# First batch: where the low halves of the shared weights are made, and the order from y to the first up product

### What does this kernel compute?

```python
x = x + tanh(g_xattn) * ssm(ctx, layernorm(x))     # selective scan, 16 states, z = layernorm(x)
x = x + tanh(g_ffn) * ffn(layernorm(x))
# ssm: u = silu(conv(in_proj(ctx))); per state n:
#   state = state * exp(delta * A[:, n]) + delta * u * B[n];  y += state * C[n]
#   y = (y + D * u) * silu(z)
# ffn, for each of 4 batches of 512 rows (512 wide, fp32):
output = (silu(x @ Ws1) * (x @ Wsg)) @ Ws2          # shared expert
for e in range(7):                                  # routed experts, top 3 weights w_e
    output = output + (silu(x @ W1[e]) * (x @ Wg[e])) @ W2[e] * w_e
```

### What does the change do?

The twelve subtractions that make the low halves of the shared expert's weights leave VectorE, where one stood behind the scans of each of states 2 to 13. GpSimd does them once the last scan is done, in front of its other work, with the two powers (the reciprocal roots for x2) between them. SyncE no longer stores a split tile behind each load of a B row; the stores of the shared step and the loads of the first routed expert's matrices come behind the loads of the next batch's rows. On VectorE, y, x1 and the statistics are now made tile by tile, and mean, variance, root and x2 by halves of two tiles. The first up product does its x_hi passes first, for which it waits for x_hi whole and for the first of its banks to be read, and then its x_lo passes.

```diff
@@ SyncE, batch 0
             for n in range(RING, DS):
                 load_b(0, n)
-                q = n - 4
-                if 0 <= q < 3 * T:
-                    store_part(q // T, 0, q % T)
-                    if q % T == T - 1:
-                        load_matrix(q // T, ("W1", "Wg", "W2")[q // T], *((w1h, w1l), (wgh, wgl), (w2h, w2l))[q // T], 1, 0)
             load_x_rows(0)
...
             load_xin(1)
             load_x(1)
+            for w in range(3):
+                load_matrix(w, ("W1", "Wg", "W2")[w], *((w1h, w1l), (wgh, wgl), (w2h, w2l))[w], 1, 0)
+                for j in range(T):
+                    store_part(w, 0, j)
             store_up(1, (0, 1, 2))
@@ TensorE
+            def first_up():
+
+                weights_ready(0, 0, 0)
+                pe.wait_ge(xh_ready, T)
+                pe.wait_ge(col_read, 1)
+                for k in range(T):
+                    three_passes(ps_h1[0][:], [half(0, 0, low)[:, k, :] for low in (0, 1)], [x_hi[:, k, :]],
+                                 ((0, 0), (1, 0)), k == 0, False)
+                pe.wait_ge(col_read, T // 2)
+                for k in range(T):
+                    mm = pe.matmul(ps_h1[0][:], half(0, 0, 0)[:, k, :], x_lo[:, k, :], start=False, stop=k == T - 1)
+                mm.then_inc(h1_done, 1)
...
-                    up(step, j)
+                    if j or some(step):
+                        up(step, j)
+                    else:
+                        first_up()
...
-                pe.wait_ge(col_read, T // 2 * (b + 1))
+                if some(b):
+                    pe.wait_ge(col_read, T // 2 * (b + 1))
@@ VectorE
-            def first_low(w, j):
-
-                hi, lo = ((w1h, w1l), (wgh, wgl), (w2h, w2l))[w]
-                raw = w_raw[w][:, :, j * P:(j + 1) * P] if w < 2 else w_raw[w][:, j]
-                dve.wait_ge(hi, j + 1)
-                dve.tensor_tensor(half(w, j, 1), raw, half(w, j, 0).bitcast(F32), ALU.subtract).then_inc(lo, 1)
...
+            def first_mean_and_var(h):
+
+                two = slice(2 * h, 2 * h + 2)
+                dve.wait_ge(x2stat, 2 * h + 2)
+                dve.memset(pause[:], 0.0)
+                for i in (2 * h, 2 * h + 1):
+                    last = dve.bn_aggr(mv[:, i, :], bn[:, i, :])
+                last.then_inc(mv_done, 1)
+                dve.wait_ge(mv_done, 2 + h)
+                dve.tensor_scalar(var_eps[:, two], mv[:, two, 1], EPS, None, ALU.add).then_inc(first_var, 1)
+
+            def first_x2(h):
+
+                dve.wait_ge(first_rstd, h + 1)
+                for i in (2 * h, 2 * h + 1):
+                    dve.tensor_scalar(st[0][:, i, :], x1[:, i, :], mv[:, i, 0:1], rstd[:, i:i + 1],
+                                      ALU.subtract, ALU.mult).then_inc(x2_ready, 1)
...
-                if 0 <= n - 2 < 3 * T:
-                    first_low((n - 2) // T, (n - 2) % T)
-            first_make_y()
-            residual(0, range(T))
-            mean_and_var(0, x2stat, x2var)
-            make_x2(0)
+            for h in range(2):
+                for i in (2 * h, 2 * h + 1):
+                    first_make_y(i)
+                    residual(0, (i,))
+                first_mean_and_var(h)
+            for h in range(2):
+                first_x2(h)
@@ GpSimd
+            def first_power(h):
+                two = slice(2 * h, 2 * h + 2)
+                pool.wait_ge(first_var, h + 1)
+                pool.tensor_tensor(rstd[:, two], var_eps[:, two], minus_half[:, two], ALU.pow).then_inc(first_rstd, 1)
+
+            def first_low(w, tiles):
+
+                hi, lo = ((w1h, w1l), (wgh, wgl), (w2h, w2l))[w]
+                for j in tiles:
+                    raw = w_raw[w][:, :, j * P:(j + 1) * P] if w < 2 else w_raw[w][:, j]
+                    pool.wait_ge(hi, j + 1)
+                    pool.tensor_tensor(half(w, j, 1), raw, half(w, j, 0).bitcast(F32), ALU.subtract).then_inc(lo, 1)
...
             power(zvar, zrstd, 0)
-            power(x2var, x2rstd, 0)
+            pool.wait_ge(scan_done, 2 * DS)
+            first_low(0, range(T))
+            first_low(1, (0, 1))
+            first_power(0)
+            first_low(1, (2,))
+            first_power(1)
+            first_low(1, (3,))
+            first_low(2, range(T))
             batch(0, 1)
```

More of the change, by code:

```diff
@@ L186, in gated_block @@
         x2rstd = sem("x2rstd")
+        first_var = sem("first_var")
+        first_rstd = sem("first_rstd")
         x2_ready = sem("x2_ready")
@@ L1123, in mean_and_var @@
                 last.then_inc(mv_done, 1)
-                dve.wait_ge(mv_done, 2 * m + (1 if stat_done is zstat else 2))
+                before = 1 if some(m) else 0
+                dve.wait_ge(mv_done, 2 * m + before + (1 if stat_done is zstat else 2))
                 dve.tensor_scalar(var_eps[:], mv[:, :, 1], EPS, None, ALU.add).then_inc(var_done, 1)
@@ L1220, in slot, with first_make_y @@
                     (bmul if r % 2 == 0 else scan)(m, n, r // 2)
[L1222 to L1227, removed]
+            def first_mean_and_var(h):
[12 more added lines that the diff above has]
+                                      ALU.subtract, ALU.mult).then_inc(x2_ready, 1)
+            def first_make_y(i):
+                dve.wait_ge(*taken(0, front_place(0, f"z{i}")))
+                dve.wait_ge(first_sum, T * (DS - 1) + i + 1)
+                dve.scalar_tensor_tensor(out=y_rows[:, i, :], in0=first_y[i][:], scalar=tgx,
+                                         in1=z2[:, i, :], op0=ALU.mult, op1=ALU.mult).then_inc(y_ready, 1)
             def make_y(m, tiles):
@@ L1247, in make_x2 @@
             def make_x2(m):
-                dve.wait_ge(x2rstd, m + 1)
+                dve.wait_ge(x2rstd, m)
                 for i in range(T):
@@ L1462, in power @@
             def power(sem_var, sem_rstd, m):
-                pool.wait_ge(sem_var, m + 1)
+                pool.wait_ge(sem_var, m + 1 if sem_var is zvar else m)
                 pool.tensor_tensor(rstd[:], var_eps[:], minus_half[:], ALU.pow).then_inc(sem_rstd, 1)
+            def first_power(h):
[8 more added lines that the diff above has]
+                    pool.tensor_tensor(half(w, j, 1), raw, half(w, j, 0).bitcast(F32), ALU.subtract).then_inc(lo, 1)
             def split_up(step, j):
```

### What does the profiler show before the change?

The page is one execution under the profiler, slowest core; times in us unless marked ns, Lnnn a source line. Parts: engine busy times, 40 slices in busy tenths (PEclk is TensorE's granted clock), DMA queues, the critical chain, the costliest instruction groups (busy, mean ns, idle before and its releaser), DMA issues.

```text
span 1389.2 us, 17937 instructions
## 1 busy us (share of the span) xinstructions
PE 1332.7 (96%) x6178; PEld 1050.0 (76%) x6178; DVE 969.5 (70%) x1116; ACT 627.2 (45%) x1024; POOL 413.8 (30%) x224
## 2 busy tenths in 40 slices
PE   7798799999999999999999999999999999999999
PEld 4454477787777787888888877888888888888887
DVE  5899867799999776689888775689888733111111
ACT  6787466765565346543543246543443222111111
POOL 0000045688898511123332120123332111111111
PEclk9899999999999999999999999999999999999999
DMA  6244426866677754554565654554565555555552
GB/s 226 84 151 159 167 92 224 298 231 235 221 268 265 284 201 162 194 168 148 187 205 192 260 197 159 189 184 142 174 203 197 200 201 192 194 182 181 181 182 90
DMA packets 90797, 266.43 MB, mean 192 GB/s; under 512 B 11473, under 2 KB 11601, under 8 KB 90337
## 3 DMA queue, kind: packets, MB, share of 16 engines
q1 hardware_dynamic: 85408, 258.26, 53.9%
q10 hardware_dynamic: 5312, 7.16, 1.5%
HBM read 207.58 MB, written 57.80 MB: 191 GB/s over the span
## 4 chain that ended last, share of the span: by engine, by line
PE 77%; DVE 14%; issue 4%; ACT 3%; DMA 0%; POOL 0%; ACTq 0%; DVEq 0%
PE ps_hg L483 23%; PE ps_h L483 21%; PE ps_y L483 16%; PE ps_y L640 8%; DVE st L1203 7%; PE ps_mid L560 6%; DVE y_rows L1209 2%; DVE st L1194 1%; PE ps_mid L524 1%; ACT dA L851 1%; DVE u L1106 1%; DVE u L1094 1%; PE ps_h L552 1%; PE ps_mid L539 0%; DMA in_w<-in_in_wT_dram 0%
## 5 line engine op out<-in xcount | busy, mean ns | idle before, releaser
L1474 POOL TENSOR_TENSOR h_lo<-h_tmp,h_hi 128x512 fp32r<-128x512 f32 x128 | 256.9, 2007 | 726.7 <-ACT h_hi L926 664.6
L483 PE MATMUL ps_h<-x_hi,w_split 128*128 128x512 f32 x1024 | 347.0, 400 | 2.4 <-DVE x_lo L1262 1.8
L483 PE MATMUL ps_hg<-x_hi,wg_split 128*128 128x512 f32 x1024 | 345.1, 398 | 0.8 <-DVE h_tmp L1333 0.8
L1203 DVE TENSOR_TENSOR_SCAN st<-dA,st 128x1024 f32<-128x1024 f32 x128 | 306.0, 2400 | 0.0
L1333 DVE TENSOR_TENSOR h_tmp<-h_tmp,ps_hg 128x512 f32<-128x512 f32 x128 | 88.1, 688 | 297.4 <-PE ps_hg L483 293.8
L483 PE MATMUL ps_y<-w_split,h_hi 128*128 128x512 f32 x1024 | 255.0, 396 | 0.2 <-ACT h_hi L926 0.2
L926 ACT ACTIVATE h_hi<-h_tmp 128x512 fp32r<-128x512 f32 x128 | 80.6, 630 | 343.3 <-DVE h_tmp L1333 343.3
L483 PEld LDWEIGHTS ps_h<-x_hi,w_split 128*128 128x128 f32 x1024 | 193.0, 188 | 42.9 <-DVE x_lo L1262 2.1
L483 PEld LDWEIGHTS ps_hg<-x_hi,wg_split 128*128 128x128 f32 x1024 | 192.4, 188 | 40.7 <-issue 1.2
L483 PEld LDWEIGHTS ps_y<-w_split,h_hi 128*128 128x128 f32 x1024 | 187.9, 188 | 38.0 <-ACT h_hi L926 0.6
L920 ACT ACTIVATE h_tmp<-ps_h 128x512 f32<-128x512 f32 x128 | 76.2, 595 | 288.8 <-PE ps_h L483 288.8
(11 more groups left out here) (147 smaller groups left out, 1101.9 us busy)
## 6 DMA issues: line engine op xcount, KB each, us to landing
w_split<-split_scratch SPq DMA_DIRECT2D x192, 512.0 KB, 4.9
wg_split<-split_scratch SPq DMA_DIRECT2D x96, 512.0 KB, 4.4
split_scratch<-w_split SPq DMA_DIRECT2D x64, 512.0 KB, 3.9
b_all<-xd_scratch SPq DMA_DIRECT2D x64, 256.0 KB, 4.1
split_scratch<-wg_split SPq DMA_DIRECT2D x32, 512.0 KB, 3.1
w_raw<-in_W_dram SPq DMA_DIRECT2D x14, 1024.0 KB, 7.9
wg_raw<-in_Wg_dram SPq DMA_DIRECT2D x7, 1024.0 KB, 9.2
dA<-in_x_dram SPq DMA_DIRECT2D x4, 1024.0 KB, 8.0
```

The lines of the kernel that those rows point to most:

```text
L483: mm = pe.matmul(out_, lhs[a], rhs[c], start=first and q == 0, stop=last and q == len(sides) - 1)
L1203: dve.tensor_tensor_scan(flat[1], flat[0], flat[1], 0.0, ALU.mult, ALU.add).then_inc(scan_done, 1)
L1474: pool.tensor_tensor(h_lo[:, j, :], h_tmp[j % 2][:], h_hi[:, j, :].bitcast(F32), ALU.subtract).then_inc(hl_ready, 1)
```

### What were the times without the change?

| what | value |
|---|---|
| median of 3 runs | 1389.78 us (1389.37 to 1391.2) |
| the profiled execution's own time | 1390.95 us |
| span of its trace | 1389.2 us |
| granted TensorE clock, mean | 0.994 |
| TensorE (PE) busy | 96% |
| VectorE (DVE) busy | 70% |
| ScalarE (ACT) busy | 45% |
| GpSimd (POOL) busy | 30% |

### Faster or slower?

Run time stayed within half a per cent, down by 0.35%.

The kernel got faster, but by little more than half of the forecast: 1385.78 us (median of 7, 1382.22 to 1386.8) against 1390.73 us for the kernel before (median of 7). The ratio is 0.9965, with an interval of 0.9956 to 0.9974. The profiled execution took 1382.22 us with a span of 1380.2 us, 9.0 us less than the span of before. It is the quickest of the seven; two of them took 1382.2 and 1382.7 us at a mean granted clock of 0.994, the other five 1385.1 to 1386.8 us at 0.990 or 0.991. So its trace has to be read with care, and a second trace of the same kernel, of an execution at 0.991, stands among the experiments. The kernel before has two groups of times too: four of its seven took 1390.7 to 1391.6 us and three 1389.4 to 1389.8 us, and its profiled execution (1390.95 us) is of the longer ones.

A forecast was written before the change was run, and what follows sets the result against it. VectorE was taken to set the pace in batch 0's scans, TensorE to be busy nearly throughout from the first up product; 7.0 + 0.6 + 0.7 + 0.2 = 8.5 us won gave 1381.3 us, 8 times in 10 between 1379 and 1385 us.

The forecast's parts named there:

- the largest term: Batch 0's scan part, where VectorE sets the pace: twelve low halves leave the chain, 7.0 us won.
- The scans: Batch 0's scans: twelve low halves leave VectorE's chain, 7.0 us won; TensorE and ScalarE keep up with 6.65 us a state.
- y to x2: Behind the last scan: VectorE's work unchanged in sum, first root hidden behind the second half's work; 0.6 us won.
- x2 comes some 3 us late: Before the first root: risk if GpSimd's six subtractions take 2 us each instead of 1.29 us.
- x_hi first: First up product: TensorE starts about 0.7 us before the last x_lo.
- The clock: First up product, at half clock (0.50) behind idle time: that stretch may shorten with the idle time, counted as 0.2 us.
- Stores and loads gathering behind the scan: Behind the scan: Wg's first high half may wait a few us for its load, mostly hidden by queued products.

### Why was the prediction partly right?

The forecast was 1381.3 us, between 1379 and 1385, and faster than before; measured were 1385.78 us against 1390.73 us. The direction and the largest term held. The median lies 0.8 us outside the range, and the gain was 4.95 us where 8.5 us (against 1389.78 us) had been forecast. The main cause of the measured gain is that the twelve subtractions left VectorE's chain of scans: from the start of state 2 to the end of the last scan it is 93.00 us against 100.23 us, 7.23 us less, and with the subtractions put back on VectorE it was 100.23 us again. The main cause of its being small is that the same subtractions, on GpSimd behind the last scan, held up VectorE's additions and x2 by 3.8 us.

By stretches, in us, from the trace of the kernel before and two traces of the changed kernel:

| stretch | before | changed, 1382.22 us | changed, 1385.75 us |
|---|---|---|---|
| start of the span to state 2 | 59.89 | 57.44 | 58.03 |
| state 2 to the end of the last scan | 100.23 | 93.00 | 92.99 |
| last scan to the first y | 2.80 | 2.78 | 2.80 |
| first y to the end of x2 | 12.20 | 15.63 | 15.61 |
| end of x2 to the first up product | 2.54 | 1.94 | 2.07 |
| first up product | 4.40 | 2.84 | 5.17 |
| gate product to the end | 1207.14 | 1206.57 | 1207.13 |
| span | 1389.2 | 1380.2 | 1383.8 |

The scans: twelve low halves leave the chain, forecast 7.0 us, measured 7.23 and 7.24 us. That TensorE and ScalarE would keep up with 6.65 us for a state was right: the fourteen states take 6.64 us each.

y to x2: the forecast took VectorE's work as unchanged in sum and saw 0.6 us to be won. This step failed, and it is the one that matters. The order by tiles and halves alone does win 0.37 us (11.83 us for 12.20, with the low halves put back on VectorE), but with GpSimd's subtractions beside it the stretch takes 15.6 us. With GpSimd idle there, in two ways (its subtractions moved into the scans, or ten of the twelve held back until x2 was made), it took 11.84 and 11.82 us, at the same order. The difference of 3.8 us is time in which VectorE's additions of x1 and its x2 stood: 1.45 and 1.82 us for 0.69, and 4.03 us for 2.13. The forecast did name GpSimd as the risk, "x2 comes some 3 us late", but by another mechanism: slow subtractions in front of the first root. They were little slowed, mostly 1.29 us and at most 1.74, and the first root was there before x2 asked for it; VectorE's own instructions were held up. The rows of before could not show it, as GpSimd had nothing to do in this stretch.

The Trainium skill states the rule, on the page "SBUF — State Buffer" in the section "SBUF: two separate sides": VectorE and GpSimd share one pair of ports as an exclusive lock. A GpSimd operation competes for it with a VectorE operation in a mode that uses two ports, and, if it reads SBUF itself, with one that has two inputs in SBUF; whichever starts first holds it for the whole instruction, and the other blocks. The traces agree. An addition with both operands in SBUF that started 0.02 us after a GpSimd subtraction of 1.29 us took 1.82 us for 0.69; one that started 0.11 us ahead of a subtraction took 0.70 us, and the subtraction 1.72; a y that reads PSUM and the statistics with one operand did not change; and a GpSimd subtraction that came in the middle of a scan took 2.40 us for 1.29.

x_hi first: forecast 0.7 us, measured 0.53 us where it was tried with the order alone, 0.60 and 0.47 us in the changed kernel. That is right within some 0.2 us, but it doesn't hold everywhere: in the two kernels with GpSimd idle up to x2 it took 2.93 and 2.80 us from x2 to the product, more than the 2.54 us of before, with part of the transposes at half clock, where the kernel before had full clock.

The clock: the forecast gave it 0.2 us to win in the first up product. This term was mis-sized, and in the traced execution of the more frequent kind it had the wrong sign. TensorE idles 4.7 us between its keep-warm products and the first transposes of x2, for 3.4 us before, and the half clock (0.50) that follows fell either on the transposes, and the product took 2.84 us, or through the product, which took 5.17 us: 1.56 us won or 0.77 us lost against the 4.40 us of before. Of 21 executions of the changed kernel 15 had the lower mean clock, 0.990 or 0.991, as that second trace. With TensorE kept busy through the gaps, four executions of four had 0.995 and 1383.0 to 1385.3 us. The page "TensorE: Matmul & The Clock Gate" of the Trainium skill says in "What's actually happening" that one and the same kernel meets the slow clock for a differing number of products from run to run. The two traces agree: the same stretch took 2.84 us at a granted clock of 1.00 and 5.17 us at 0.51.

Stores and loads gathering behind the scan were forecast as mostly hidden, and they were. From the gate product to the end the slower execution took as long as before, and ScalarE made the first high half of the next Wg without a gap in front of it. But the slack is small: with ten of the low halves held back until x2 was made, the load of the next W1 and the stores behind it came some 12 us later, TensorE stood idle for 5.1 us in the products behind, and the kernel was no faster than the changed one (1386.77 against 1386.02 us).

The sum, for the kind that came most often: -7.24 us in the scans, +3.41 us from y to x2 (3.8 lost, 0.4 won), -0.47 us to the product, +0.77 us in it, makes -3.5 us; for the other kind -7.23 + 3.43 - 0.60 - 1.56, -6.0 us. The ratios measured on three occasions, 0.9965, 0.9956 and 0.9973, are gains of 3.8 to 6.1 us and lie between and around the two. The times go with the kinds: where three of four executions had the higher clock the medians lie 5.8 us apart, where one of ten had it, 3.5 us. Beside the first seven executions the kernel before had its longer times more often (median 1390.73 us, later 1389.6 and 1389.56), so up to 1.1 us of the 4.95 us may belong to the comparison and not to the change. The profiled execution alone would have told 9.0 us: 2.45 us of that lie before state 2, in work that the change doesn't touch. Of the eight traces of this study, all with the same work up to that point, six reach state 2 at 57.4 to 58.4 us and two, that of before and that with TensorE kept busy, at 59.9 us. The two at 59.9 are among the longer times of their kernels (1390.95 and 1385.25 us). Why it differs stays open, as does what decides, in a given execution, where the half clock falls.

### What carries over to other kernels?

In this kernel the work moved to GpSimd was free only where VectorE at that time waited, read PSUM or ran statistics; beside additions, products and scans out of SBUF it can cost VectorE more (1.03 us for one subtraction within the scans) than doing the work itself (0.60 us), so list VectorE's operands in the target stretch before such a move. Holding the moved work back to avoid the collision can cost as much as the collision where loads and stores wait for it. And where a kernel's times fall into groups, take a trace of each: the first one here was the quickest of seven and showed 9.0 us for a gain of 5 or less.

### What did the runs show that was not expected?

A subtraction of GpSimd that takes 1.29 us took 2.40 us beside a scan of VectorE, and the multiplications behind then 3.36 us for 2.34: both engines pay in turn, and the state was 1.03 us longer. The four x2, with one SBUF operand and scalars per row, were also held up (4.03 us for 2.13), while the statistics, with one SBUF operand too, were not (0.69 us); x2 runs at 0.48 us for 512 elements where the statistics need 0.62 us (1.92 and 2.46 us for four in the kernel before). Whether that faster form is what makes x2 collide isn't shown.
